# Expert stage: rows routed through HBM to units of one expert

## The chip, the cores and the metric

The kernel runs on one core of a Trainium2 chip. Its time is the device time of one execution in microseconds (us), and the median of several runs is quoted. A profile shows one execution on the engines of the core: TensorE (PE, with its weight loads as PEld), VectorE (DVE), ScalarE (ACT), GpSimd (POOL) and SyncE (SP). SP does no arithmetic here; it issues DMA transfers. POOL computes, and issues the indirect transfers.

## The reference

The program is one block of a graph network: 3,125 tokens of width 256, 50,000 edges sorted by destination.

```python
xn = layernorm(x)
x = x + gnn(xn, edges) + mix(xn)      # mix: 4 layers, linear attention and feed-forward (1,024 wide)
t = layernorm(x)
logits = t @ router_w.T                # 8 experts
probs = softmax(logits); rw, re = top_k(probs, 2); rw = rw / max(sum(rw), 1e-12)
combine = zeros(3125, 8); combine[token, re] = rw
out = t
for e in range(8):
    y = gelu(t @ w1[e] + b1[e]) @ w2[e] + b2[e]     # 256 -> 256 -> 256
    out = out + combine[:, e] * y
return x + out
```

The loop over experts multiplies every token with every expert, but `combine` is zero except for the two experts of largest logit. The change concerns this last part: from the last layer norm (`t`) to the end.

## The kernel before

Tokens are handled in tiles of 125 rows; five tiles are a group (`GT` = 625 rows), five groups are all rows. SBUF holds the residual stream X and, transposed and split, the normalised tokens FT. Every product is done in three passes of half-precision (f16) halves: a number is split into a high part (hi) and the residue (lo), and hi·hi, hi·lo and lo·hi are summed in PSUM. The helper `mm3` (L560) issues them, so nearly all products have that line. ScalarE writes hi, VectorE subtracts to get lo. Synchronisation is by semaphores written out by hand; each engine runs its own program in order, and the order of work is the order of the code.

**Start.** The first stage normalises x, stores its halves to `xn_hl` (L265) and builds the list of edge units on VectorE (L1319, L1321 are steps of it). SP then issues two index loads (L289, each behind a value loaded from SBUF, L285) and POOL the first eight indirect gathers (L446, 128 rows of 1 KB each). SP's layer loop begins with the layer's parameters PRM (L296), then weights STB (L300), and further index loads.

**Layers.** Four layers, 122 edge units in all; POOL gathers rows of neighbours while TensorE runs attention and feed-forward products. SP's queue carries weights and index loads. In the graph network after it the ScalarE, TensorE and VectorE loops run over the five groups again; x is loaded once more (QS, `in_x`).

**Last norm and logits.** For each group g VectorE runs `last_norm(g)`: the norm of five tiles into H1 (L1251), the statistics of group g+1 (L1243), the lo halves of the tokens (`tokens_lo`, L1702), the residual of group g+2 (L1696), a share of the expert weights (`mw_lo`, L1709) and the logits of group g-1 (L1714). TensorE transposes the tiles and forms logits, ScalarE writes the hi halves (FT) and expert weights (KV), POOL computes the reciprocal deviations (`rstd`, L365 to L369) and adds the tokens to X (L520), H1 being one buffer. When all five groups are done VectorE runs one chain of small dependent operations over all 25 tiles (125x200 elements each, L1753 to L1795): softmax, two largest, weights CB.

**Expert stage.** A loop of 5 groups and 8 experts, 40 steps. In each, TensorE forms the first layer `e1` (24 products of 128 rows of output with 375 or 250 columns into FFP) of the next expert between the second layer `e2` (30 products of 125x256 into TM) of the present one. ScalarE applies Gelu twice to each piece of FFP (hi half L1204, then in place L1206), VectorE forms lo (`expert_lo`, L1805) and adds the weighted output to X (`expert_out`, L1814). All operands lie in SBUF, and weights have addresses made from the loop's counter:

```python
def e2(g, e, q, tiles):
    x = g * E + e
    for j in tiles:
        ...
        mm3(TM[:TT, j % 2, :D], lambda s, k: HID[:, s, 2 * q + k, j * TT:(j + 1) * TT],
            lambda s, k: MW[:, s, ds(e * (4 * D) + (2 * D + k * D), D)], KC)
```

The bias b1 goes into the Gelu; b2 is added once per group by a product of the combine weights with the table of b2 (`combine_b2`, L882). SP stores each finished group to the output (L350).

## Time and profile before

| quantity | value |
|---|---|
| median of 3 runs | 1881.78 us (1880.83 to 1887.9) |
| span of the profiled execution | 1871.9 us |
| own device time of the profiled execution | not on the page; the median of the runs lies 9.9 us over the span |
| PE busy (matmul) | 1590.1 us, 85% of the span |
| PEld busy (weight load) | 1258.2 us, 67% |
| DVE busy | 1228.2 us, 66% |
| ACT busy | 971.9 us, 52% |
| POOL busy | 749.6 us, 40% |
| mean granted TensorE clock | 0.946 of full |

How it is read: busy shares are means over stages. The span runs from the first instruction to the last. PE and PEld overlap. On the page, `L560` is line 560 of the kernel, `out<-in` are the program's buffers, and `x5` after a group is its count. The clock is given as a share of 2.4 GHz, so 0.50 is 1.2 GHz. A wait in square brackets at the end of a timeline row says how long the engine idled ahead of it and what ended that.

### The profile page before, as it was taken

The page shows a single profiled execution, that of the slowest core. Times are in us where ns is not written, and L with a number is a line of the kernel's source. Part 1 is how long each engine was busy: PE and PEld are TensorE (multiplying, and loading weights), DVE is VectorE, ACT ScalarE, POOL GpSimd, SP SyncE. Part 2 cuts the span into 40 slices and gives each one's busy share as a digit, 9 for nine tenths or more (in the row PEclk, how much of TensorE's full clock was granted, in tenths as well). Part 3 has the DMA queues.
Part 4 walks back from the last instruction along what each step waited for, and adds up shares of the span by engine and source line. Part 5 has one row for each costly group of instructions (what it writes and reads, how often), then busy time and mean ns, then how long its engine had stood idle before and what let it go on. Part 6 is the DMA issues. An engine that isn't in the chain of part 4 may idle for free.

```text
span 1871.9 us, 41467 instructions
## 1 busy us (share of the span) xinstructions
PE 1590.1 (85%) x11687; PEld 1258.2 (67%) x11687; DVE 1228.2 (66%) x3619; ACT 971.9 (52%) x2287; POOL 749.6 (40%) x894
## 2 busy tenths in 40 slices
PE   0278799988889998869999896999897868999998
PEld 0156588876668886647888664888775656787776
DVE  4779676758866775976776595777544585555554
ACT  3765455556445564645555454456535734454443
POOL 3243666642466662356665334666432040000000
PEclk9999899999989999989999996999988957999999
DMA  3121222220122221012222102267631220000000
GB/s 99 47 61 31 75 82 81 78 56 19 37 80 81 80 78 39 28 46 82 78 78 67 34 27 59 74 81 76 62 63 60 69 73 1 14 0 14 14 14 15
DMA packets 65651, 100.62 MB, mean 54 GB/s; under 512 B 27620, under 2 KB 46578, under 8 KB 65530
## 3 DMA queue, kind: packets, MB, share of 16 engines
q0 software_dynamic: 23424, 63.99, 15.2%
q1 hardware_dynamic: 42106, 35.17, 6.4%
q8 instruction: 57, 0.93, 0.2%
q14 instruction: 64, 0.52, 0.1%
HBM read 92.72 MB, written 6.40 MB: 53 GB/s over the span
## 4 chain that ended last, share of the span: by engine, by line
PE 56%; DVE 12%; issue 9%; ACT 8%; POOL 6%; DMA 5%; DVEq 1%; ACTq 0%; SPq 0%; POOLq 0%
PE TM L560 24%; PE FFP L560 20%; PE TM L637 4%; POOL KV L446 3%; ACT FT L959 2%; DMA QS<-in_x 2%; PE TM L582 2%; PE PT L711 2%; ACT PT L961 2%; PE PT L552 2%; DMA X<-in_x 2%; POOL RS L367 1%; DVE H L1251 1%; ACT HID L1023 1%; DVE HID L1418 1%
## 5 line engine op out<-in xcount | busy, mean ns | idle before, releaser
L446 POOL DMA_INDIRECT KV<-xn_hl,IDXR x488 | 468.0, 959 | 247.1 <-issue 160.2
L560 PE MATMUL FFP<-FT,WBs 128*128 (+2 forms) x1920 | 286.1, 301 | 16.4 <-DVE FT L1258 10.6
L560 PE MATMUL TM<-WBs,HID 128*125 128x256 f16 x2400 | 286.4, 277 | 7.4 <-DVE X L1512 7.4
L560 PEld LDWEIGHTS TM<-WBs,HID 128*125 128x125 f16 x2400 | 265.7, 138 | 17.0 <-issue 10.1
L959 ACT ACTIVATE FT<-PT,PRM 128x250 f32 (+3 forms) x240 | 132.0, 550 | 244.9 <-PE PT L552 244.9
L560 PEld LDWEIGHTS FFP<-FT,WBs 128*128 128x128 f16 x1920 | 187.1, 99 | 95.9 <-DVE FT L1258 11.4
L1072 ACT ACTIVATE HID<-FFP,PRM 128x375 f16<-128x375 f32 x320 | 168.2, 526 | 138.1 <-PE FFP L560 138.0
L1532 DVE TENSOR_TENSOR HID<-FFP,HID 128x375 f16<-128x375 f32 x320 | 145.7, 478 | 57.8 <-ACT FFP L1074 57.3
L1204 ACT ACTIVATE HID<-FFP,EB 128x375 f16<-128x375 f32 (+1 forms) x160 | 83.7, 523 | 146.1 <-PE FFP L560 146.1
L1074 ACT ACTIVATE FFP<-FFP,PRM 128x375 f32<-128x375 f32 x320 | 159.5, 498 | 0.0
L560 PE MATMUL TM<-KV,HID 128*125 128x256 f16 (+1 forms) x1200 | 153.0, 275 | 5.9 <-DVE X L1836 3.7
L1512 DVE SCALAR_TENSOR_TENSOR X<-TM,X 125x256 f32 (+1 forms) x200 | 84.1, 421 | 112.3 <-PE TM L582 107.9
L560 PE MATMUL TM<-WAs,FT 128*125 128x512 f16 x600 | 145.1, 383 | 14.4 <-DVE QS L1463 13.9
L461 POOL TENSOR_TENSOR QN<-QS,RINV 125x256 f32<-125x256 f32 x100 | 59.0, 615 | 215.1 <-DVE RINV L1475 215.1
L560 PEld LDWEIGHTS TM<-KV,HID 128*125 128x125 f16 x1200 | 131.4, 136 | 19.5 <-DVE X L1814 12.0
L560 PE MATMUL FFP<-FT,KV 128*128 (+2 forms) x960 | 144.0, 300 | 0.3 <-issue 0.3
L1258 DVE TENSOR_TENSOR FT<-PT,FT 128x500 f32 (+1 forms) x132 | 77.5, 588 | 87.5 <-ACT PT L961 87.2
L1814 DVE SCALAR_TENSOR_TENSOR X<-TM,Z,X 125x256 f32 (+1 forms) x200 | 92.6, 477 | 58.8 <-PE TM L560 58.4
L637 PE MATMUL TM<-KV,OH 128*125 128x256 f16 x976 | 127.3, 274 | 2.2 <-DMA KV<-xn_hl,IDXR 1.2
L961 ACT ACTIVATE PT<-PT,PRM 128x250 f32<-128x250 f32 (+1 forms) x240 | 126.1, 525 | 0.0
L552 PE MATMUL PT<-IDF,H 125*128 125x125 f32 x290 | 52.1, 321 | 81.9 <-DVE FT L1258 42.8
L560 PEld LDWEIGHTS FFP<-FT,KV 128*128 128x128 f16 (+1 forms) x960 | 93.6, 99 | 39.7 <-issue 6.0
(224 smaller groups left out, 2773.3 us busy)
## 6 DMA issues: line engine op xcount, KB each, us to landing
STB<-in_wb SPq DMA_DIRECT2D x20, 410.0 KB, 3.3
KV<-xn_hl,IDXR POOLq DMA_INDIRECT x488, 2.8
STA<-in_wa SPq DMA_DIRECT2D x25, 205.0 KB, 3.0
WBs<-in_mw SPq DMA_DIRECT2D x5, 819.5 KB, 4.2
X<-in_x SPq DMA_DIRECT2D x5, 625.0 KB
xn_hl<-KV SPq DMA_DIRECT2D x5, 625.0 KB
QS<-in_x SPq DMA_DIRECT2D x5, 625.0 KB
out<-X SPq DMA_DIRECT2D x5, 625.0 KB
```

The lines of the kernel that those rows point to most:

```text
L446: pool.indirect_dma_start(out=GAT[:, r, c, :], out_offset=None, in_=a["xn_hl"], in_offset=bass.IndirectOffsetOnAxis(ap=IDXR[:, r, 2 * c:2 ...
L552: last = pe.transpose(PT[:, i % 2, c * 250 + t * TT:c * 250 + (t + 1) * TT], H[:, 2 * i + t, c * P:(c + 1) * P], IDF[:TT, :TT])
L560: last = pe.matmul(out, lhs(x, k), rhs(y, k), start=(k == 0 and s == 0), stop=(not more and k == chunks - 1 and s == len(PASSES) - 1))
L637: last = pe.matmul(TM[:TT, u % 2, :D], OH[:, u, c, :], GAT[:, u, c, s * D:(s + 1) * D], start=(c == 0 and s == 0), stop=(c == EC - 1 and s ...
L959: act.activation(ft(0, c, g * GT + off, w), ps, ACT.Identity, bias=bias[:, c:c + 1], scale=scale[:, c:c + 1]).then_inc(U.hi, 1)
L961: act.activation(ps, ps, ACT.Identity, bias=bias[:, c:c + 1], scale=scale[:, c:c + 1]).then_inc(U.hi, 1)
L1072: act.activation(HID[:, 0, m, off:off + w], ps, ACT.Gelu, bias=PRM[:, 8 + m:9 + m], scale=1 / W_UP).then_inc(S["g_hi"], 1)
L1074: act.activation(ps, ps, ACT.Gelu, bias=PRM[:, 8 + m:9 + m], scale=1 / W_UP).then_inc(S["g_hi"], 1)
L1204: act.activation(HID[:, 0, 2 * q + m, off:off + w], ps, ACT.Gelu, bias=EB1[:, ds(e * KC + m, 1)], scale=1 / W_UP).then_inc(S["eg_hi"], 1)
L1512: v.scalar_tensor_tensor(x, TM[:TT, j % 2, :D], scale, x, ALU.mult, ALU.add).then_inc(evac, 1)
L1532: v.tensor_tensor(HID[:, 1, m, off:off + w], FFP[:, 2 * (m % 2) + p, :w], HID[:, 0, m, off:off + w], ALU.subtract).then_inc(S["g_lo"], 1)
L1814: v.scalar_tensor_tensor(xt_, TM[:TT, j % 2, :D], CB[:, :, :].rearrange("p t e -> p (t e)")[:, ds(g * (TG * E) + e + j * E, 1)], xt_, ALU. ...
```

## The change

The expert stage no longer multiplies each row with each expert. Each token is copied to two slots in HBM, sorted by expert; units of 128 consecutive slots belong to one expert, and a unit is multiplied with that expert alone.

- **Slots in HBM.** `xd` has 25,728 slots of 258 numbers (256 values, the expert's code, the destination row): for either half of the groups (groups 0 to 2, groups 3 and 4) and each expert as many as the half has tokens. `yd` has a row for each of the two choices of each token. Unused slots need a harmless content, so SP writes all of `xd` ahead with a fill tile (`fill_rows`): one tile before the layer loop, behind a wait for `fill_ready` from POOL, then 20 stores of ten tiles in the layers' feed-forward part.
- **Routing by group.** VectorE's `route(g-1)` (13 operations: two largest logits and masks) and `place(g-1)` (8 operations: weights and slot numbers) stand inside `last_norm(g)`. TensorE forms the rank of each token within its expert with `ranks`; ScalarE writes code, destination and an exponential with `payload`. POOL's `dispatch(g)` then scatters the group's ten tile rows (five tiles, two choices) with indirect transfers. The normalised rows lie in XR, which has two halves; norm g waits until group g-2 has been scattered (`dispatched`) and added to X.
- **Unit table.** `unit_table(h)` runs once for each half on VectorE and lists, for each unit, first slot, expert number and code: 37 and 27 units, 64 in all, a number fixed in the code (the most that any routing can need).
- **Units.** After the table of the second half, TensorE runs 64 slots. In slot s it transposes the rows of unit s+2, loads the expert number of unit s+1 into a register, runs `e1(s+1)` (14 products with 128 columns, two of them the bias) and `e2(s)` (7 products with 256 columns, one of them the bias). SP loads the rows (`load_rows`, behind a register load of the first slot), ScalarE does one copy and two Gelus, VectorE forms two lo halves, the destination rows and the output YU; POOL scatters YU to `yd`. The ring has `UR` = 4 places.
- **Combining.** VectorE's `weigh` adds the two weighted rows of `yd` to X: groups 0 to 2 inside slots 44 to 58 with `yd` loaded by SP (`load_y`) between the rows of units, groups 3 and 4 after the last unit.
- **Also.** The combine chain over all tiles, `combine_b2` and the transposes of the combine weights are gone; both biases are now products with one-rows, prepared on POOL and through a small store and load (`eb_hl`).

The core of the difference (SP, POOL, TensorE, ScalarE and VectorE in turn):

```diff
+ROWW = D + 2
+HALVES = ((0, 1, 2), (3, 4))
+CAPS = tuple(-(-len(h) * GT // P) * P for h in HALVES)
+UN = tuple((2 * len(h) * GT - E) // P + E for h in HALVES)
+NU = sum(UN)
+UR = 4
...
+            sp.wait_ge(S["fill_ready"], 3)
+            fill_rows(NFILL - 1, 1)
             with sp.Fori(0, L) as l:
...
                     edges_of(l * NG + g + 1)
+                    fill_rows((l * NG + g) * FILLS, FILLS)
...
+            def load_rows(u, r):
+                start = sp.value_load(ROWT[0:1, ds(u, 1)], min_val=0, max_val=SPARE)
+                hold(sp, S["fu_lo"], B["fu_lo"] + u + 1)
+                hold(sp, S["dest"], B["dest"] + u + 1)
+                sp.dma_start(XU[:, r, :], a["xd"][ds(start, P), :]).then_inc(xu_loaded[r], 16)
+            def load_y(g):
+                sp.dma_start(YC[:, g % 2, :, :], a["yd"][ds(2 * g * GT, 2 * GT), :]
+                             .rearrange("(j p two) d -> p j (two d)", j=TG, two=2)).then_inc(yc_loaded[g % 2], 16)
...
+            load_units(9, 12)
+            sp.wait_ge(S["yu"], B["yu"] + UN[0] + UR + 2)
+            load_y(0)
+            load_y(1)
+            load_units(12, 14)
+            sp.wait_ge(S["cmb"], B["cmb"] + 2 * TG)
+            load_y(2)
+            load_units(14, NU // UR)
+            for g in HALVES[0]:
+                store_out(g)
+            for r in range(UR):
+                sp.wait_ge(yu_stored[r], FETCHED[r] + 16 * (NU // UR))
+            load_y(3)
+            load_y(4)
...
             gathers(0, range(EXTRA))
+            pool.memset(FILL[:, 0:D], 0.0).then_inc(S["fill_ready"], 1)
+            pool.memset(FILL[:, D:D + 1], -1.0).then_inc(S["fill_ready"], 1)
+            pool.iota(FILLI, pattern=[[0, 1]], base=2 * N, channel_multiplier=1).then_inc(S["fill_step"], 1)
+            pool.wait_ge(S["fill_step"], 1)
+            pool.tensor_scalar(FILL[:, D + 1:D + 2], FILLI, -1.0, 0.0, ALU.mult, ALU.add).then_inc(S["fill_ready"], 1)
...
+            def dispatch(g):
+                pool.wait_ge(S["slots"], B["slots"] + g + 1)
+                pool.wait_ge(S["pay"], B["pay"] + 2 * g + 2)
...
+                for j in range(TG):
+                    for k in range(2):
+                        t = g * TG + j
+                        pool.indirect_dma_start(
+                            out=a["xd"], out_offset=bass.IndirectOffsetOnAxis(ap=SLT[:, k, t:t + 1], axis=0),
+                            in_=XR[:, g % 2, j, :], in_offset=None).then_inc(dispatched[g % 2], 16)
...
+            def scatter(u, r):
+                pool.wait_ge(S["dest"], B["dest"] + u + UR + 1)
+                hold(pool, S["yu"], B["yu"] + u + 3)
+                pool.indirect_dma_start(
+                    out=a["yd"], out_offset=bass.IndirectOffsetOnAxis(ap=DEST[:, r:r + 1], axis=0),
+                    in_=YU[:, r, :], in_offset=None, bounds_check=2 * N - 1, oob_is_err=False).then_inc(yu_stored[r], 16)
...
+            def e1(u, r, e):
+                out = FFP[:, r, 0:2 * P]
+                pe.wait_ge(S["fu_lo"], B["fu_lo"] + u + UR + 1)
+                pe.wait_ge(S["hu_lo"], B["hu_lo"] + u + 1)
+                for m in range(KC):
+                    mm3(out[:, m * P:(m + 1) * P],
                         lambda s, k: MW[:, s, ds(e * (4 * D) + (k * D + m * P), P)],
+                        lambda s, k: FU[:, r % 2, s, k * P:(k + 1) * P], KC, more=True)
+                    last = pe.matmul(out[:, m * P:(m + 1) * P], B1P[:, ds(e * D + m * P, P)], ONE2, start=False, stop=True)
+                last.then_inc(S["e1_mm"], 1)
+            def slot(i, r, e, last=False):
+                s = i * UR + r
+                if not (last and r + 2 >= UR):
+                    turn_rows(s + 2, (r + 2) % UR, i + (r + 2) // UR)
...
+                    following = expert_of(s + 1)
+                    e1(s + 1, (r + 1) % UR, following)
+                e2(s, r, e)
...
+            pe.wait_ge(S["table_ready"], B["table_ready"] + 2)
...
+            def unit_gelu(u, r):
+                act.wait_ge(S["e1_mm"], B["e1_mm"] + u + 1)
+                act.activation(HU[:, r % 2, 0, :], FFP[:, r, 0:2 * P], ACT.Gelu, scale=1 / W_UP).then_inc(S["hu_hi"], 1)
+                act.activation(FFP[:, r, 0:2 * P], FFP[:, r, 0:2 * P], ACT.Gelu, scale=1 / W_UP).then_inc(S["hu_hi"], 1)
...
+            def last_norm(g):
+                if g >= 2:
+                    v.wait_ge(dispatched[g % 2], FETCHED[UR + (g % 2)] + 16 * 2 * TG * (g // 2))
+                    v.wait_ge(S["x_tok"], g)
+                norm(U3, g, tile_of(g), lambda j: XR[:, g % 2, j, 0:D])
...
+                if g:
+                    route(g - 1)
                 tokens_lo(g, (0, 1))
...
+                if g:
+                    place(g - 1)
                 tokens_lo(g, (2,))
...
+            def destination(u, r, q):
+                if not (isinstance(q, int) and q == 0):
+                    v.wait_ge(yu_stored[r], FETCHED[r] + 16 * q)
+                v.wait_ge(xu_loaded[r], LISTED[r] + 16 * q + 16)
+                v.tensor_scalar(DEST[:, r:r + 1], EUB[:, ds(u, 1)], XU[:, r, D:D + 1], XU[:, r, D + 1:D + 2],
+                                ALU.is_equal, ALU.subtract).then_inc(S["dest"], 1)
...
+            def slot(i, r, t=None, last=False):
+                s = i * UR + r
+                if not (last and r + 2 >= UR):
+                    rows_lo(s + 2, (r + 2) % UR)
+                    destination(s + 2, (r + 2) % UR, i + (r + 2) // UR)
+                if t is not None:
+                    weigh(t, 0, None)
+                if not (last and r + 1 >= UR):
+                    gelu_lo(s + 1, (r + 1) % UR)
+                if t is not None:
+                    weigh(t, 1, 2 * t + 1)
+                unit_out(s, r, i)
```

Three places show how the instructions of an engine stand. On SP, at the start, between the first index loads and the second ones (IDXR are indices, PRM the layer's parameters, STB weights; ISA rows are waits and address instructions), before:

```order
L289 DMA IDXR<-in_edges 128x8
L293 UNCONDITIONAL_BRANCH
L293 ISA
L296 ISA
L296 DMA PRM<-in_prm 128x20
L299 ISA
L300 ISA
L300 DMA STB<-in_wb 128x820
```

The same place now:

```order
L354 DMA IDXR<-in_edges 128x8
L360 DMA xd<-KV 128x258
L365 UNCONDITIONAL_BRANCH
L365 ISA
L368 ISA
L368 DMA PRM<-in_prm 128x20
L371 ISA
L372 ISA
L372 DMA STB<-in_wb 128x820
```

The store of the fill tile (from KV to `xd`) has come between the index loads and the loop, and PRM and STB stand behind it.

On POOL, in the last norm (VE, RS, MR are the variance, reciprocal deviation and shift of a group), before:

```order
L520 TENSOR_TENSOR X<-X,H 125x1280
L230 ISA
L365 TENSOR_SCALAR VE<-MV 125x5
L366 ISA
L367 TENSOR_TENSOR RS<-VE,EXPO 125x5
L368 REGISTER_ALU
L369 TENSOR_TENSOR MR<-MV,RS 125x5
L523 REGISTER_ALU
L523 COMPARE_AND_BRANCH
```

The same place now, written out by group (the `xd` rows are the scatters of `dispatch`):

```order
L676 TENSOR_TENSOR X<-X,Z 125x1280
L687 DMA xd<-Z 25728x258 x10
L489 TENSOR_SCALAR VE<-MV 125x5
L491 TENSOR_TENSOR RS<-VE,EXPO 125x5
L493 TENSOR_TENSOR MR<-MV,RS 125x5
L676 TENSOR_TENSOR X<-X,Z 125x1280
L687 DMA xd<-Z 25728x258 x10
```

The reciprocal deviations of a group now stand ahead of the scatters of an earlier one, ten scatters stand between two groups, and the rows are read from XR (a part of Z).

On TensorE, in the expert stage (FFP is the first layer's output, TM the second's), before, the end of one step's first layer and the second layer behind it:

```order
L560 ISA
L560 MATMUL FFP<-FT,KV 128x375 x2
L560 ISA
L560 MATMUL FFP<-FT,KV 128x375
L560 MATMUL FFP<-FT,KV 128x250 x6
L901 REGISTER_ALU
L560 MATMUL TM<-KV,HID 125x256 x6
```

Now, the end of one unit's second layer and the beginning of the next slot (PT takes the transposed rows, QN holds the table of b2):

```order
L743 ISA
L743 MATMUL TM<-KV,Z 128x256 x2
L1104 ISA
L1104 MATMUL TM<-QN,Z 128x256
L1080 MATMUL PT<-IDF,Z 128x128 x2
L1084 TENSOR_LOAD H
L1084 ISA x2
L743 ISA
L743 MATMUL FFP<-Z,KV 128x128 x2
L743 ISA
L743 MATMUL FFP<-Z,KV 128x128
L743 ISA
```

A register load (TENSOR_LOAD) stands in each slot ahead of the first layer's products, an address instruction stands ahead of nearly every one or two products, and the products are narrower.

## Rows read from the trace of the kernel before

**Rows 1.** Busy time by stretch (windows view): us, engines, clock, DMA share, GB/s.

```profile
core 0: us, PE busy (x) PEld busy (x) DVE busy (x) ACT busy (x) POOL busy (x), PEclk, DMA share, GB/s
1500.00:1550.00 50.00, 35.59 (x206) 30.53 (x206) 40.28 (x109) 17.49 (x24) 22.75 (x20) 0.50 0.21 68
1572.00:1640.00 68.00, 64.42 (x498) 51.55 (x497) 36.11 (x87) 30.37 (x71) 0.00 (x0) 1.00 0.03 10
1865.00:1871.00 6.00, 0.00 (x0) 0.00 (x0) 0.00 (x0) 0.00 (x0) 0.00 (x0) 0.69 0.30 104
```

**Rows 2.** Timeline, expert stage: start, us of it, engine, instruction, count.

```profile
1640.01 1.48 PE L560 MATMUL TM<-KV,HID 128*125 128x256 f16 x12
1641.02 0.45 ACT L1206 ACTIVATE FFP<-FFP,EB 128x250 f32<-128x250 f32 x1
1641.64 0.41 DVE L1805 TENSOR_TENSOR HID<-FFP,HID 128x250 f16<-128x250 f32 x1
...
1864.74 0.27 SPq L350 DMA_DIRECT2D out<-X  x1
```

**Rows 3.** Timeline, last norm, routing, first expert step.

```profile
1513.98 1.70 DVE L1251 TENSOR_SCALAR H<-X,RS,MR 125x256 f32 x5
...
1523.01 1.86 DVE L1709 SCALAR_TENSOR_TENSOR KV<-WBs,KV 128x1639 f32 x1
1524.79 1.70 DVE L1251 TENSOR_SCALAR H<-X,RS,MR 125x256 f32 x5
...
1550.02 3.36 PE L560 MATMUL FFP<-RW,FT 128*125 128x8 f16 x30 [0.93 <-DVE FT L1702]
...
1557.59 0.37 DVE L1776 TENSOR_TENSOR Z<-Z 125x200 f32<-125x200 f32 x1
...
1566.36 3.31 PE L560 MATMUL FFP<-FT,KV 128*128 x12
```

**Rows 4.** Timeline at the start of layer 0; transfers (KB, us to landing).

```profile
111.22 0.40 ACT L1012 ACTIVATE KV<-TM 125x256 f16<-125x256 f32 x1
...
114.14 0.94 POOL L446 DMA_INDIRECT KV<-xn_hl,IDXR  x1 [0.30 <-issue]
...
PRM<-in_prm SPq DMA_DIRECT2D x4, 10.0 KB, 2.2
```

**Rows 5.** Chain of waits (start, us), and its transfers: a 625 KB load.

```profile
1404.28 7.38 DMA QS<-in_x
...
QS<-in_x SPq DMA_DIRECT2D x5, 625.0 KB
```

**Rows 6.** Chain of waits, list building on VectorE.

```profile
65.71 0.19 DVE SEG L1319
65.92 0.20 DVE HID L1321
```

**Rows 7.** POOL's timeline and transfers: indirect gathers.

```profile
604.08 0.95 POOL L446 DMA_INDIRECT KV<-xn_hl,IDXR  x1 [0.30 <-issue]
605.33 0.95 POOL L446 DMA_INDIRECT KV<-xn_hl,IDXR  x1 [0.30 <-issue]
...
KV<-xn_hl,IDXR POOLq DMA_INDIRECT x488, 2.8
```

**Rows 8.** Chain of waits and transfers: SP's first index load.

```profile
97.31 0.66 SPq L285
98.50 5.58 DMA IDXR<-in_edges
...
IDXR<-in_edges SPq DMA_DIRECT2D x122, 4.0 KB, 1.8
```

**Rows 9.** TensorE's timeline; one line's own durations (ns, least/median/most).

```profile
427.33 0.71 PE L698 MATMUL FFP<-IDF,HID 128*125 128x128 f32 x5
...
439.91 1.84 PE L711 MATMUL PT<-KV,HID 125*128 125x128 f16 x30
...
L698 PE MATMUL FFP<-IDF,HID x200: 271/272/374, 110.1 to 1127.9; 128*125 128x128 f32 x100
```

More of the change, by code:

```diff
@@ L529, in _ @@
+            with pool.Fori(0, NU // UR) as i:
+                for r in range(UR):
+                    scatter(i * UR + r, r)
         @block.tensor
@@ L855, in _, with ranks @@
             turn_r(1, 1)
+            def ranks(g):
+                h = 0 if g in HALVES[0] else 1
+                t0 = HALVES[h][0] * TG
+                out = FFP[:TT, 1, 0:TG * E]
+                pe.wait_ge(S["ss"], B["ss"] + g + 1)
+                if g:
+                    pe.wait_ge(S["slots"], B["slots"] + g)
+                s0 = g * TG + 1 + h
+                pe.matmul(out, ONESH[:, 0:TT], SS[:, s0 - 1:s0 + TG - 1, :].rearrange("p t e -> p (t e)"), start=True,
+                          stop=False, skip_group_check=True)
+                for i in range(2, TG + (s0 - h - 1 - t0)):
+                    lost = max(0, i - (s0 - h - 1 - t0) - 1)
+                    pe.matmul(out[:, lost * E:], ONESH[:, 0:TT],
+                              SS[:, s0 + lost - i:s0 + TG - i, :].rearrange("p t e -> p (t e)"), start=False, stop=False,
+                              skip_group_check=True)
+                pe.matmul(out, LT, SS[:, s0:s0 + TG, :].rearrange("p t e -> p (t e)"), start=False, stop=True,
+                          skip_group_check=True).then_inc(S["rank_mm"], 1)
+                if g == HALVES[h][-1]:
+                    for t in range(t0, (g + 1) * TG):
+                        last = pe.matmul(FFP[:, 2, 0:E], ONESH, SS[:, t + 1 + h, :], start=(t == t0),
+                                         stop=(t == (g + 1) * TG - 1))
+                    last.then_inc(S["cnt_e"], 1)
@@ L942, in _ @@
+            e1(0, 0, expert_of(0))
+            with pe.Fori(0, NU // UR - 1) as i:
+                e = expert_of(i * UR)
+                for r in range(UR):
+                    e = slot(i, r, e)
+            i = NU // UR - 1
+            e = expert_of(i * UR)
+            for r in range(UR):
+                e = slot(i, r, e, True)
         @block.scalar
@@ new lines, in slot @@
+            def slot(s, r, last=False):
+                if not (last and r + 2 >= UR):
+                    act.wait_ge(S["e1_mm"], B["e1_mm"] + s + 1)
+                    rows_hi(s + 2, (r + 2) % UR)
+                if not (last and r + 1 >= UR):
+                    if not (isinstance(s, int) and s == 0):
+                        act.wait_ge(S["e2_mm"], B["e2_mm"] + s)
+                    unit_gelu(s + 1, (r + 1) % UR)
+            rows_hi(0, 0)
+            rows_hi(1, 1)
+            unit_gelu(0, 0)
@@ L1226, in _ @@
+            for r in range(UR):
+                slot(r, r)
+            with act.Fori(1, NU // UR - 1) as i:
+                for r in range(UR):
+                    slot(i * UR + r, r)
+            for r in range(UR):
+                slot(NU - UR + r, r, True)
         @block.vector
@@ L1858, in _, with rows_lo @@
[L1858 to L1864 removed]
+            v.wait_ge(S["moe_consts"], 14)
+            for g in range(NG):
+                last_norm(g)
+            route(NG - 1)
+            place(NG - 1)
+            unit_table(1)
+            def rows_lo(u, r):
+                v.wait_ge(S["fu_hi"], B["fu_hi"] + u + 1)
+                v.tensor_tensor(FU[:, r % 2, 1, :], PT[:, r % 2, 0:2 * P], FU[:, r % 2, 0, :], ALU.subtract).then_inc(S["fu_lo"], 1)
@@ new lines, in _ @@
+            v.wait_ge(S["x_tok"], NG + 1)
+            rows_lo(0, 0)
+            destination(0, 0, 0)
+            rows_lo(1, 1)
+            destination(1, 1, 0)
+            gelu_lo(0, 0)
+            T0 = (UN[0] + UR + 3) // UR
+            for r in range(UR):
+                slot(0, r)
+            with v.Fori(1, T0) as i:
+                for r in range(UR):
+                    slot(i, r)
+            for i in range(T0, NU // UR):
+                for r in range(UR):
+                    t = (i - T0) * UR + r
+                    slot(i, r, t if t < len(HALVES[0]) * TG else None, i == NU // UR - 1)
@@ L1867 @@
+            for t in range(len(HALVES[0]) * TG, NT, TG):
+                for j in range(TG):
+                    weigh(t + j, 0, None)
+                for j in range(TG):
+                    weigh(t + j, 1, 2 * t + j + 1)
 def kernel(**inputs):
```

543 lines of the change are left out of this document (295 added, 248 removed).

## The prediction

> **What bounds the kernel now.** I read the stages first: busy time and granted clock by stretch [rows 1]. In the expert stage TensorE is busy for 64.4 of 68 us at a clock of 1.00, with VectorE and ScalarE at about half: TensorE is the bound there. In the stage ahead of it, where the last norm runs and logits are formed, TensorE is busy for 35.6 of 50 us, but at a clock of 0.50, and VectorE is the fuller engine with 40.3 of 50. Then the timeline gives the borders: the expert stage runs from its first full step at 1566.4 to the last output store at 1864.7 [rows 2, 3], 298 us, for 25,000 token rows (8 experts times 3,125), and the span ends 7 us later at 1871.9. The median of the runs is 1881.8, 9.9 us over the span; I work in the span and add that at the end. A measurement of this kernel tells about 0.5% from no change.
>
> The change cuts the expert rows from 25,000 to 64 x 128 = 8,192. What it pays for this lies in five places; times below are on the clock of the trace before.
>
> **1. Start, +8 us.** SP now waits for `fill_ready` ahead of the layer loop, and PRM is the first load behind that wait. POOL makes the fill rows after its eight first gathers, the last of which starts at 114.1 and takes 0.94 [rows 4]. Four small POOL operations (estimate: 1.0 us), two issues of about 0.3 on SP (the last store's took 0.27 [rows 2]) and a landing of 2.2 [rows 4] bring PRM at 119. ScalarE asks for it just ahead of the copy that ran at 111.2 [rows 4], and the whole of layer 0 stands behind ScalarE there: +8 (6 to 10). The 20 other fills (1.3 MB each) lie beside the feed-forward part, behind the index loads on SP; I cost them at nothing, since each takes 4 to 7 us when spread over the 16 engines (625 KB take 7.4 us [rows 5], and a transfer of that kind fills 0.30 of the engines [rows 1]), and the gathers are a group ahead. Without that cover it is at most 20 x 5 us.
>
> **2. The last norm, from 10.8 us a group to 24 to 28.** A group step was 10.8 us, norm to norm (1513.98 to 1524.79 [rows 3]). Each now carries the routing of the group before, 13 + 8 small chained VectorE operations. Such operations come every 0.21 us in the list building [rows 6]: +4.4, and about 0.8 for the rank products on TensorE. So `place` ends 10.8 + 5.2 - 2.3 (the residue behind it, of which the 1.86 split [rows 3] is the bulk) = 13.7 us into a step; in group 3, which has no residual left to add, about 10.4. Only then can POOL scatter the ten tile rows of that group. Indirect transfers start every 1.25 us [rows 7], and one lands 2.8 us after its issue [rows 7]: 0.2 + 9 x 1.25 + 2.8 = 14.3. Norm g writes the half of XR from which group g-2 was scattered, so from g = 2 on VectorE waits for that landing, and everything in the step waits behind VectorE: norm 1 at 1514.0 as before, norm 2 at 1514.0 + 13.7 + 14.3 = 1542.0, norm 3 at 1570.2 (13.9 + 14.3), norm 4 at 1594.9 (10.4 + 14.3). The scatter of rows to HBM is not in the trace; below, it could be as cheap as the POOL time alone (0.95 + 0.3), above, as dear as a queued 4 KB transfer, 5.6 [rows 8]. I take the gather's 2.8, the nearest row; both ends move this term by under 10 us.
>
> Group 4 then needs 8 us to its tokens, 3.4 + 0.2 for the logits at the low clock [rows 3], 2.8 + 0.2 for the route, 1.2 for ranks, 1.9 for `place` and 4.3 for the unit table (four operations over 320 columns, by the 0.37 of 200 columns [rows 3] about 0.5 each, and eleven of 0.21): the first unit can run at 1617. POOL, however, still has the scatters of groups 3 and 4 in its queue, 25 us from 1602.5: the first unit's output leaves at 1627.6 and lands at 1630.6. VectorE's `destination` of unit 4 waits for that, and the lo half of unit 3 is queued behind it. The flow of units therefore starts at 1631 with slot 2, against 1566 before.
>
> **3. The unit flow, 2.4 us a slot.** TensorE: two transposes (five in 0.71 us, of which the last takes 0.27, so 0.11 each [rows 9]), 0.22; twelve products and two bias products with 128 columns; seven with 256. Thirty with 128 columns take 1.84 [rows 9], 0.056 each at the full clock; twelve with 256 take 1.48 [rows 2], 0.11 each. So 14 x 0.056 = 0.78, and 7 x 0.11 = 0.77. Here, though, the weights' address comes from a register, with an address instruction ahead of nearly every one or two products, so the 128-column ones could cost from 0.056 to 0.11 each: 0.78 to 1.53; I take 1.05, nearer the pitch at 128 columns. The expert's number is loaded from SBUF by TensorE's own sequencer. SP's such load took 0.66 [rows 8]; some is covered by products still in the array: 0 to 0.75, I take 0.35. Sum 2.4, ends 1.8 and 3.3. VectorE (four operations, 0.41 or less [rows 2]) and ScalarE (three of 0.45 [rows 2]) have under 1.6 and hide. Next to it runs a loop of two slots: output of unit s-2 (0.4), hand-over to POOL (0.2), landing (2.8), `destination` (0.2), lo half and output of unit s (0.8): 4.4 / 2 = 2.2 a slot. The two are close; TensorE sets the pace by a little. 61 slots x 2.4 = 146, +4 for the first slots at half clock, which is the level that [rows 1] shows for the stage ahead.
>
> The Trainium skill, page "DMA: Bandwidth & Descriptors", section "Anatomy of one DMA — SWDGE (gpsimd) path", says that most of the fixed cost of such a transfer is the confirmation that its last byte was written, and that this is heaviest into HBM. The gathers of the trace write SBUF, so no row here shows it. If it added 1 us, as an estimate, the loop would be 2.7 a slot and the total about 18 us more; the sum goes by the 2.8.
>
> **4. Combine of the first half inside the flow, +20 us.** At slot 41 SP issues two loads of 1.28 MB with 125 partitions each. A load of 625 KB of that shape lands in 7.4 us [rows 5], and such a transfer fills 0.30 of the 16 DMA engines [rows 1]. So one takes about 13 us, two about 24. The rows of unit 48 and later are queued behind them on SP's queue; a 4 KB index load behind a 625 KB store landed after 5.6 us where 1.8 is usual [rows 8], so a later transfer does not overtake. Unit 48's rows, wanted four to five slots later (11 us), come about 13 us late; the 30 `weigh` operations (0.42) on the two-slot loop add 6 to 7.
>
> **5. End, +38 where 7 were.** Last output and its scatter 3.6, two loads of 1.28 MB 24.3, ten `weigh` operations 3.8, a 625 KB store about 6.6.
>
> **Sum.** 1631 + 146 + 4 + 20 + 38.5 = 1839.5, and 8 for the start: a span of 1848, 24 us under 1871.9. The median then is 1881.8 - 24 = 1858.
>
> **Rivals.**
> - **Units at half clock (slower).** A unit is short and waits on transfers. For it: the 0.50 of [rows 1] with TensorE busy for 71% of the stretch. Against: products there have 8 columns or are transposes, here 128 and 256. Price: 0.44 + 1.57 + 1.54 + 0.35 = 3.9 a slot, 61 x 1.5 = 91 more: 1949. It decides from a slot of 2.8, where the gain is gone. The Trainium skill, page "TensorE: Matmul & The Clock Gate", section "HAM oscillation — how this bites in real kernels", tells of this: short matmul bursts between DMA waits fall back to the low clock again and again. The sum above goes by the 1.00 of the expert stage.
> - **A dear slot at full clock.** Every product at 0.11 and the whole register load exposed, 3.3 a slot, or a scatter that lands after 5 us, (1.6 + 5) / 2 = 3.3: 61 x 0.9 = 55 more, 1913. The bound of a product is where 256 columns stand, so it can't be excluded.
> - **A cheaper path.** 1.8 to 2.0 a slot (address instructions hidden, register load covered; the loop is then the bound unless writes land in 2 us) and loads that do not hold up unit 48: 25 + 13 less, with some less at the end: 1815.
> - **The rows are not cut.** Excluded: the count of units is fixed in the code, whatever the routing.
>
> **How the numbers follow.** Forecast (1830 to 1890) 0.50, cheaper path 0.20, dear slot 0.17, half clock 0.13. Faster by over 0.5% means under 1872.4: 0.20 + 0.50 x 0.76 = 0.58. Within 0.5%, to 1891.2: 0.10 of the forecast and 0.05 of the dear slot, 0.15. Slower: 0.27. The range of 1800 to 1925 leaves out the half clock and the far end of the cheaper path. The likeliest case's own range is 1830 to 1890.
>
> **What would show it.** PRM issued at about 117 and ScalarE idle 8 us at 111; VectorE waiting for the landing of POOL's scatters ahead of norms 2, 3 and 4, with 24 to 28 us from norm to norm; units every 2.4 us at a clock of 1.00; a gap of over 10 us near unit 48; TensorE done 38 us before the end. I am wrong on the pace if a slot takes over 2.8 us or under 2.1, on the routing if the norms wait for something else, and on the sign if the clock of the unit stage is near 0.5.

## The result, and the profile after

The changed kernel takes 1936.32 us (median of 4 runs, 1934.54 to 1944.05) where the kernel before takes 1882.05: a ratio of 1.0275, with a 95% interval of 1.0243 to 1.0308. It is slower, and outside the stated range. The profiled execution took 1944.05 us with a span of 1942.3. Executions of one kernel spread by some 20 us, and the longer ones show the lower mean clock: of 13 of the kernel before, the shortest took 1868.72 us at 0.950, the longest 1888.98 at 0.933.

The view by stretch of the changed kernel, with the columns of [rows 1]:

```profile
1520.00:1550.00 30.00, 16.12 (x80) 13.29 (x81) 25.88 (x74) 10.67 (x16) 11.38 (x11) 0.50 0.18 57
1550.00:1580.00 30.00, 7.48 (x46) 6.31 (x46) 11.15 (x39) 3.16 (x5) 16.50 (x14) 0.50 0.25 71
...
1700.00:1750.00 50.00, 38.66 (x329) 28.27 (x327) 20.90 (x58) 15.03 (x44) 13.62 (x14) 0.93 0.24 71
...
1909.00:1930.00 21.00, 0.00 (x0) 0.00 (x0) 4.05 (x10) 0.00 (x0) 0.00 (x0) 0.50 0.32 119
```

In the unit stage (third row) the clock is 0.93, but TensorE is busy for 38.7 of 50 us where it was for 64.4 of 68 [rows 1]. In the last row, the end, VectorE alone works a little and 0.32 of the DMA engines are busy.

The places that the prediction named, by the starts of VectorE's norms, of its unit outputs (64, those of units 2 and 3 and the last stand here) and of what stands at the start of layer 0:

```profile
119.94 0.39 ACT L1206 ACTIVATE KV<-TM 125x256 f16<-125x256 f32 x1 [7.93 <-DMA PRM<-in_prm]
...
1538.69 1.70 DVE L1447 TENSOR_SCALAR Z<-X,RS,MR 125x256 f32<-125x256 f32 x5
...
1572.85 1.70 DVE L1447 TENSOR_SCALAR Z<-X,RS,MR 125x256 f32<-125x256 f32 x5 [17.44 <-DMA xd<-Z]
...
1607.59 1.71 DVE L1447 TENSOR_SCALAR Z<-X,RS,MR 125x256 f32<-125x256 f32 x5 [17.30 <-DMA xd<-Z]
...
1637.90 1.70 DVE L1447 TENSOR_SCALAR Z<-X,RS,MR 125x256 f32<-125x256 f32 x5 [11.61 <-DMA xd<-Z]
...
1680.69 0.41 DVE L2061 TENSOR_SCALAR Z<-TM 128x256 f32<-128x256 f32 x1
1682.72 0.42 DVE L2061 TENSOR_SCALAR Z<-TM 128x256 f32<-128x256 f32 x1 [0.77 <-PE TM L1104]
...
1905.17 0.42 DVE L2061 TENSOR_SCALAR Z<-TM 128x256 f32<-128x256 f32 x1 [0.87 <-PE TM L1104]
```

ScalarE idles 7.93 us for PRM; norms 2, 3 and 4 wait for the scatters (DMA xd<-Z), 34.2, 34.7 and 30.3 us from norm to norm where [rows 3] have 10.8. The output of unit 2 starts at 1680.69, that of unit 3 at 1682.72. All these waits were named. The size of the first was right; the steps between norms were forecast at 24 to 28 us. The chain of waits through one slot and the turn of TensorE's loop (a turn comes after every fourth slot; "issue" is time in which TensorE waits for nothing but its own program):

```profile
1721.06 0.22 PE PT L1080 x2
1721.28 0.55 issue
1721.83 0.60 PE FFP L743 x6
1722.43 0.12 PE FFP L1095
1722.55 0.53 PE FFP L743 x6
1723.08 0.12 PE FFP L1095
1723.20 0.08 issue
1723.28 0.84 PE TM L743 x6
1724.13 0.11 PE TM L1104
1724.23 0.92 issue
1725.15 0.43 PE PT L1080 x2
1725.59 0.67 issue
```

A slot is TensorE alone: transposes 0.22, the register load 0.55, e1 1.37 and e2 0.95, with 0.08 between: 3.2. At the turn 0.92 more stands idle, and the load 0.67. From unit 3 to unit 41 (1816.78) this gives 134.1 / 38 = 3.53 us a slot.

### The profile page after: what moved, and what is told of

Read it like the earlier page. It is cut to its first block, busy times and chain, and to the rows that moved or that the text cites. A ratio compares the mean times of both kernels' runs of the same rounds, so it can differ in the third digit from the quotient of the medians.

```text
span 1942.3 us, 41427 instructions
## 1 busy us (share of the span) xinstructions
PE 1489.5 (77%) x10994; PEld 1164.3 (60%) x10995; DVE 1203.6 (62%) x3644; ACT 899.5 (46%) x2163; POOL 886.2 (46%) x1031
## 4 chain that ended last, share of the span: by engine, by line
PE 46%; DVE 12%; DMA 11%; issue 11%; POOL 10%; ACT 8%; DVEq 1%; SPq 1%; ACTq 0%; POOLq 0%
PE TM L743 18%; PE FFP L743 14%; POOL KV L570 4%; PE TM L820 4%; POOL xd L687 2%; PE TM L765 2%; DMA QS<-in_x 2%; PE PT L894 2%; ACT FT L1153 2%; ACT PT L1155 2%; DMA yd<-Z 2%; DMA X<-in_x 2%; PE PT L735 1%; POOL RS L491 1%; DMA FT<-yd 1%
## 5 line engine op out<-in xcount | busy, mean ns | idle before, releaser
L743 PE MATMUL FFP<-FT,WBs 128*128 (+2 forms) x1920 | 286.9, 302 | 21.1 <-DVE FT L1454 10.8
L704 POOL DMA_INDIRECT yd<-Z x64 | 62.3, 974 | 168.1 <-DVE Z L2061 90.4
L820 PEld LDWEIGHTS TM<-KV,OH 128*125 128x125 f16 x976 | 110.8, 137 | 7.3 <-issue 4.8
L743 PEld LDWEIGHTS TM<-WAs,FT 128*125 (+1 forms) x600 | 78.7, 139 | 57.6 <-issue 14.0
L743 PE MATMUL FFP<-Z,KV 128*128 128x128 f16 x768 | 81.5, 241 | 34.5 <-issue 28.1
L735 PE MATMUL PT<-IDF,H 125*128 125x125 f32 x240 | 40.0, 303 | 87.6 <-DVE FT L1454 52.4
L743 PE MATMUL TM<-M,FT 128*125 128x256 f16 x600 | 96.9, 303 | 7.8 <-DVE M L1814 7.7
L1591 DVE TENSOR_SCALAR OH<-IOTA,LOC 128x125 f16<-128x125 f16 x488 | 93.8, 275 | 5.1 <-DVE LOC L1585 0.7
```

What stands on the lines that cost most here:

```text
L704: pool.indirect_dma_start(out=a["yd"], out_offset=bass.IndirectOffsetOnAxis(ap=DEST[:, r:r + 1], axis=0), in_=YU[:, r, :], in_offset=None, ...
L743: last = pe.matmul(out, lhs(x, k), rhs(y, k), start=(k == 0 and s == 0), stop=(not more and k == chunks - 1 and s == len(PASSES) - 1))
L820: last = pe.matmul(TM[:TT, u % 2, :D], OH[:, u, c, :], GAT[:, u, c, s * D:(s + 1) * D], start=(c == 0 and s == 0), stop=(c == EC - 1 and s ...
L1591: last = v.tensor_scalar(OH[:, u, c, :], IOTA[:, :], LOC[:, u, c:c + 1], None, ALU.is_equal)
```

## The experiments

Spans of single profiled executions differ by up to 17 us in the layers alone, so most of the runs, which are single executions, are read by the stretch that the edit touches; the times between VectorE's outputs (unit 3 to 41 for the slot, 41 to 63 for the part with the combine, and the last output to the span's end) carry the verdicts. Of the changed kernel they are 3.53 a slot, 88.4 and 37.1 us.

**One expert number for all units.**

```diff
-                    following = expert_of(s + 1)
+                    following = only      # loaded once, ahead of the loop
```

> TensorE loads one expert's number once, ahead of the unit loop, and uses it for all 64 units (so all units use the weights of one expert; the output differs). Address instructions stay. Theory A (TensorE's own program sets the pace: in each slot it stands idle 0.55 to 0.63 us behind the register load, and at the loop's turn 0.92 and 0.67): a slot falls from 3.53 to about 2.8 us, the span by 40 to 45 us. Theory B (the two-slot loop through VectorE, POOL and the write to HBM sets the pace): slot stays at 3.4 to 3.5, span within 8 us of 1942.

Measured: 1892.46 us; a slot takes 2.30 us. Most address instructions of the products had gone from TensorE's loop too, since the addresses stay in registers: 28 in 60 us (1700 to 1760), about one a slot, where the changed kernel has 168 in 50. What the expectation said of them is wrong, and the slot fell below its 2.8. Theory A holds, but the run takes away loads and addresses together. What is left is the loop through VectorE and POOL. VectorE there (timeline):

```profile
1721.28 0.27 DVE L2051 TENSOR_SCALAR Z<-H,Z 128x1 uint32 x1 [1.82 <-DMA yd<-Z]
1721.47 0.41 DVE L2056 TENSOR_TENSOR Z<-FFP,Z 128x256 f16<-128x256 f32 x1
1721.80 0.42 DVE L2062 TENSOR_SCALAR Z<-TM 128x256 f32<-128x256 f32 x1
```

The destination (L2051) waits 1.82 us for a scatter's landing in every second slot; outputs come in pairs, 1.2 and 3.4 us apart. The prediction gave 4.4 for the pair, 4.6 was measured. In this loop the clock is 1.00, e1 takes 0.78 and e2 about 0.77: the low ends of the prediction's prices.

**The expert a constant.**

```diff
-            only = expert_of(0)
+            only = 0      # and addresses written as constants
```

> As the run with one load, but the expert is a constant, so weights have fixed addresses and no register load or address instruction of the expert is left on TensorE. If address instructions make the 128-column products dear (0.083 to 0.09 us where the trace of before has 0.061 each for thirty), e1 falls from 1.27 to about 0.85 and e2 from 0.95 to 0.8, the slot to 2.2 to 2.3 us: span some 75 us under 1942. If the price lies in the products themselves (weights change with each product), slot as in the run with one load, 2.8. If the loop through POOL takes over, 2.3 to 2.8 with VectorE waiting for the write's landing.

Measured: 1877.28 us, 2.29 us a slot: no change against one load, as in both the loop through POOL sets the pace and TensorE's program differs by one address instruction a slot. Of the 15 us between them 13.9 lie ahead of the last norm. So this run does not tell address instructions from loads.

**Four buffers for the normalised rows.**

```diff
-                if g >= 2:
-                    v.wait_ge(dispatched[g % 2], ...)
+                if g >= 4:
+                    v.wait_ge(dispatched[0], ...)
```

> The normalised rows have four buffers instead of two, so norms 2 and 3 wait for no scatter and norm 4 for that of group 0. Theory C (norms wait for the scatters of the group two before, 17.4, 17.3 and 11.6 us): those waits go, a step is 13 to 15 us, POOL's 50 scatters follow one another at 1.49 us (75 us from 1553.6) and the first unit's output leaves near 1632 instead of 1668.99: the span falls by 35 to 45 us. Rival D (the scatters themselves slow down when they follow without a pause, or tokens and logits at the low clock set the step): gain under 20 us.

Measured: 1893.91 us. From norm 0 to the output of unit 2 it takes 120.0 us (1510.38 to 1630.35), before this edit 152.5 (1528.15 to 1680.69): 33 us less, just under theory C's 35 to 45; the rest of the 50 us by which the span fell lies ahead of norm 0, where the edit changes nothing. The waits for scatters go. The steps are 16.7, 18.2 and 21 us, not 13 to 15: norm 3 now waits for POOL, whose reciprocal deviations stand in its queue behind ten scatters (timeline of VectorE):

```profile
1555.76 4.54 DVE L1451 TENSOR_SCALAR Z<-X,RS,MR 125x256 f32<-125x256 f32 x5 [2.92 <-POOL MR L495]
```

**Fills issued by ScalarE, none on SP.**

```diff
-                    fill_rows((l * NG + g) * FILLS, FILLS)     # SP
+                    fill_rows((l * NG + g) * FILLS, FILLS)     # ScalarE, ahead of gelu(n)
```

> The fills of the slots are issued by ScalarE instead of SP, and nothing on SP waits for the fill tile. Start: layer 0's PRM is issued at about 102 instead of 117, 8 us less for certain. Layers 1 to 3: theory E (index loads and weights stand behind 1.3 MB fills in SP's queue, so that gathers come late): the 14 us that layers 2, 3 and the stage behind them are longer than before go, in all 20 to 23 us off the span. Rival F (fills take transfer time from the gathers wherever they are issued from): only the 8 us of the start, 6 to 10 in all.

Measured: 1935.52 us. PRM was issued at 101.78 instead of 117.21. From there to the first load of x behind the layers it took 1296.4 us, against 1288.0 in the changed kernel and 1280.5 before; but in the changed kernel layer 0 goes on 2.7 us behind PRM, in the other two only some 9 us behind it. Counted from ScalarE's first copy behind its wait for PRM (110.91, 119.94 and 111.22) the layers take 1287.3, 1285.3 and 1271.4 us: the run gains the 9 us of the start and nothing behind it. POOL waits for index loads for 26.0 us, against 19.1 in the changed kernel and 9.2 before. Theory E falls: another queue does not help.

**One register load of five numbers for four slots.**

```diff
-                e = expert_of(i * UR)
+                es = experts_of(i * UR, UR + 1)      # used in the four slots
```

> TensorE loads the expert numbers of four slots with one register load of five values at the top of its loop instead of one value per slot and one more at the loop's turn; address instructions of the products stay as they are (in the run with one load for all units the program kept the addresses in registers, so both had gone there: its expectation, which said that they stay, was wrong on this). If the register loads are the price (0.55 to 0.63 us idle in each slot, 0.92 and 0.67 at the turn): a slot falls from 3.53 to 2.8 to 2.9 us, the units' flow by 40 us. If the address instructions are the price and the loads only stand where TensorE would wait for them: a slot stays above 3.2, the flow gains under 15 us.

Measured: 1925.60 us, 3.16 us a slot: between the two theories. By the chain most slots without a load take 1.8 to 2.8 us, but the turn holds TensorE for 2.35 us (chain: `1729.04 2.34 issue`), and the granted clock falls behind it: six products of e2 then take 1.46 instead of 0.84, the first slot 3.3 to 3.5 us, and the clock of the stretch is 0.86. Much of the price of the loads stays, gathered in one place.

**The yd loads in two pieces.**

```diff
+                for lo, hi in ((0, 112), (112, TT)):
+                    sp.dma_start(YC[lo:hi, g % 2, :, :], rows[lo:hi])...
```

> Each load of yd rows (125 partitions, 1.25 MB) is issued as two, of 112 and 13 partitions. Theory G (a transfer of 125 partitions is spread over few of the 16 DMA engines, 0.30 of them are busy in the last 40 us): the two loads at the end take 12 us instead of 22, the end 26 instead of 37 us, and the gap of 13.2 us between the outputs of units 45 and 46 shrinks under 7; 15 to 20 us in all. Theory H (the rows of 2 KB or HBM set the rate): end and gap stay within 3 us.

Measured: 1918.86 us. The end falls from 37.1 to 28.4 us, the part with the combine from 88.4 to 78.4, and the gap of 13.2 us ahead of unit 46 is gone (one of 7.0 stands three units earlier). Theory G holds. The row of the end's loads by stretch, beside that of the changed kernel's 0.32 and 119 GB/s:

```profile
1893.50:1905.50 12.00, 0.00 (x0) 0.00 (x0) 4.05 (x10) 0.00 (x0) 0.00 (x0) 0.50 0.87 208
```

The Trainium skill, page "DMA: Bandwidth & Descriptors", section "Why a DMA increments its semaphore by 16 and not by 1", says that a transfer is spread over the largest number of engines, at most 16, that divides the slowest dimension of both its sides. By that rule, as an estimate, 125 partitions go over 5 of the 16 engines, a share of 0.31, and 112 over all of them. The 0.32 agrees with the first, and the 0.87 lies near the second.

**Destinations formed late**, on top of one register load for all units.

```diff
-                    destination(s + 2, (r + 2) % UR, i + (r + 2) // UR)
...
+                destination(s, r, i)
                 unit_out(s, r, i)
```

> On top of the run with one register load: VectorE forms the destination of a unit's rows just ahead of that unit's output, not two slots earlier, so that the wait for a scatter's landing closes a loop of four slots instead of two. If that two-slot loop (pairs of 1.2 and 3.35 us, VectorE waiting 1.8 us for the landing) sets the pace there: a slot falls from 2.28 to 1.9 to 2.0 us, TensorE's own work, 11 us over slots 4 to 41. If the rows of later units, whose loads wait for the destination, come late instead: no gain, and TensorE waits for the loads.

Measured: 1899.27 us, 2.56 us a slot, slower than 2.30. The second possibility came: the rows' loads are issued later, and TensorE waits for them in each slot:

```profile
1717.49 0.44 PE L1080 MATMUL PT<-IDF,Z 128*128 128x128 f32 x2 [0.61 <-DMA Z<-xd]
```

**Combinations.** These compute all outputs; each stands against several executions of the kernel before.

> All outputs computed. Four buffers of rows (33 us less in the last norm), the fill tile waited for behind PRM (8 less), one register load for four slots (40 less or under 15), and the yd loads in two pieces (15 to 20 less, or nothing): 1936 - 33 - 8 - 40 - 15 = 1840 by the theories so far, 45 us under the kernel before; by their rivals 1936 - 33 - 8 - 10 = 1885, no different from it.

Measured: 1862.38 us against 1879.85, ratio 0.9923 (0.9892 to 0.9954): faster than the kernel before by under 1%, and less than the theories' sum, since the register load gave 14 us, not 40 (3.17 a slot).

> All outputs computed. The first combination with the destinations formed just ahead of a unit's output. In slots 4 to 41 TensorE's own program sets the pace there (2.0 to 2.5 us and a turn of 5 to 6), so no change in these. From slot 42 on the landing of a scatter takes up to 6.6 us beside the yd loads and closes the two-slot loop: theory B (that loop matters there) says 8 to 15 us less than 1862. If instead rows of later units come late because their loads wait for the destination: no gain or up to 10 us more.

Measured: 1875.31, ratio 0.9971 (0.9942 to 1.0001): 3.44 us a slot. Late destinations lose here too.

> All outputs computed. As the second combination, with the fills in the attention part and each output store issued as two, of 112 and 13 partitions. By theory F' 5 to 10 us less than the second combination, by its rival the same or more; the stores at the end are worth 3 us if a transfer of 125 partitions is spread over few engines. 1840 to 1850 if all hold.

Measured: 1866.43, ratio 0.9931 (0.9903 to 0.9958), short of the 1840 to 1850; 3.43 a slot, as it has the late destinations too.

**Fills in the attention part.** The edit moves `fill_rows` behind `load_wb(l, g)`.

> The 20 fills of 1.3 MB stand on SP behind the weight loads of the layers' attention part, where POOL has no gathers to make, and not behind the index loads of the feed-forward part; the fill tile is waited for behind PRM. Theory F' (the fills delay the index loads and gathers that run at the same time, whoever issues them; with fills on ScalarE the first load of x after the layers came 15.6 us later than before all the same): from PRM of layer 0 to that load it takes 1280.5 us as in the kernel before, where the changed kernel took 1288 and the run with fills on ScalarE 1296. Rival: the weight loads now come late behind the fills and the layers lose as much, 1288 or more.

Measured: 1917.60 us, 1278.5 us from PRM to the load of x. By itself this looks like theory F', and POOL waits 12.7 us for index loads instead of 19.1, but the third to fifth combinations, with the same layers, took 1282, 1292 and 1288. A single execution does not settle it.

**Register loads without the bounds check.**

```diff
-                return pe.value_load(EIDX[0:1, ds(u, 1)], min_val=0, max_val=E - 1)
+                return ...(EIDX[0:1, ds(u, 1)], ..., skip_runtime_bounds_check_because=...)
```

> The changed kernel with TensorE's register loads as they are (one value in each slot and one more at the turn), but without the bounds check that follows each (two instructions, 0.15 and 0.02 us long on its sequencer by the trace). Theory K (the sequencer stands at the check until the value has come; without it the load runs beside the products ahead): the idle time before e1 falls from 0.6 to under 0.3 us, a slot from 3.53 to 3.1. Rival M (the load itself blocks the sequencer, and the check costs only its own 0.17 us): a slot falls by 0.2 to 3.3, the flow by 10 to 13 us.

Measured: 1927.27 us, 3.21 us a slot: 0.32 less, which lies between K (3.1) and M (3.3). The idle time ahead of e1 is 0.26 to 0.56 us, not 0.55 to 0.67. Four slots with their turn hold five loads, so the check is about 0.26 us of each load's price (4 x 0.32 / 5), somewhat under half of it.

> All outputs computed. Four buffers of rows, fills in the attention part, one load of five expert numbers for four slots without the bounds checks (ten instructions, 0.8 us, at each turn of the loop that took 2.35 us), yd loads and output stores in two pieces, destinations where the changed kernel has them. By theory K and by M the turn falls to 1.5 us or less: 12 us under the first combination for this, 3 for the stores and 0 to 10 for the fills: 1835 to 1850, that is a ratio of 0.976 to 0.985 to the kernel before. If the turn stays at 2.35, 1855.

Measured: 1834.29 us (1829.28 to 1842.69) against 1885.86, ratio 0.9727 (0.9692 to 0.9762): 2.81 us a slot, 68.5 for the part with the combine, 25.3 at the end. This version beats both kernels. Its chain in a slot without a load, and the turn behind it:

```profile
1704.81 0.22 PE PT L1084 x2
1705.03 0.39 PE FFP L747 x6
1705.42 0.12 PE FFP L1101
1705.55 0.50 PE FFP L747 x6
1706.05 0.15 PE FFP L1101
1706.20 0.08 issue
1706.28 0.84 PE TM L747 x6
1707.12 0.11 PE TM L1110
1707.23 1.30 issue
```

The slot is 2.4 us where the one with fixed addresses needs 0.22 + 0.78 + 0.77 = 1.8: 0.6 is the price of the address instructions at the full clock. It is a price of TensorE's program, not of the products: behind a stretch at the lower clock, in which the program gets ahead of the products, a slot with the same instructions takes 1.77 us (1714.62 to 1716.39). The turn is 0.9 to 1.3 us instead of 2.35.

> All outputs computed. As the fourth combination, with one expert number loaded in each slot (no check) instead of five at the turn. Theory K: loads hide beside products, so this is as fast as the fourth combination or up to 10 us faster. Rival M: a load blocks for 0.45 us in each slot, so it is 10 to 20 us slower than the fourth.

Measured: 1858.19 us, ratio 0.9856 (0.9822 to 0.9891), 3.23 a slot, 24 us slower than the fourth. A load in each slot still holds TensorE up at the full clock: rival M, for the load itself.

**The fills alone, on the kernel before.**

```diff
+                    fill_rows((l * NG + g) * FILLS, FILLS)      # in the kernel before; nothing reads xd
```

> The kernel before with the fills alone: the fill tile is made on POOL and xd is filled by 21 stores on SP at the places where the changed kernel has them, except that PRM does not wait for the tile; xd is read by nobody. The prediction costed these fills at nothing (beside other work). If they delay index loads and gathers: 1 to 16 us slower than the kernel before, 8 by the middle of the single looks. If the spread of single looks (1273 to 1296 us from PRM of layer 0 to the first load of x behind the layers, 1280.5 in the kernel before) is the spread of any kernel from run to run: within 3 us of the kernel before.

Measured: 1889.07 us against 1885.38, ratio 1.0027 (1.0003 to 1.0051): the fills cost 5 us (0.6 to 9.6). POOL waits for index loads there as in the changed kernel (view of waits, of the kernel with fills alone and then of the changed one):

```profile
POOL KV L463 <- DMA IDXR<-in_edges: 18.4, 2, 12.4
```

```profile
POOL KV L570 <- DMA IDXR<-in_edges: 18.8, 2, 12.3
```

The kernel before waits 4.2 us for an index load in these layers. So 14 us more of waiting on POOL stand beside 5 us more of time; that the gathers' lead makes up for the rest is not shown.

## Why the prediction was wrong

By its own steps, in the span (predicted 1848, measured 1942.3, 94 us apart):

| step | predicted | measured | apart |
|---|---|---|---|
| start, PRM | +8 | +7.9 | 0 |
| layers and graph network up to norm 1 | 0 | +16.8 | 17 |
| norm 1 to norm 4 | 80.9 | 99.2 | 18 |
| norm 4 to the output of unit 2 | 36.1 | 42.8 | 7 |
| unit 2 to the last output | 170 | 224.5 | 54 |
| end | 38.5 | 37.1 | -1 |

**The unit flow** is the step that failed most: the term of 2.4 us a slot was mis-sized, 3.53 by measure, beyond the 2.8 at which the prediction called its pace wrong. From unit 3 to unit 41 that is 43 us, and the same price in the 22 slots of the part with the combine 25 more; the combine itself (9 less) and the 4 us added for the low clock take some back. That TensorE sets the pace was right; that it does so by a little was not: the loop of two slots needs 2.3 a slot (run with one load).

The parts of the slot: the products themselves cost the low end (1.8 us by the run with one load). Address instructions cost 0.6 where the choice of 1.05 for e1 left 0.27. The register load costs 0.55 to 0.67 where 0.35 was taken from a range of 0 to 0.75; the run without the check puts somewhat under half of it on the check. The turn of the loop, with a second register load, was not in the sum at all: 1.1 us in four slots. The rest is the clock, which falls behind the turn's pause (1.00 from 1715.37 to 1726.26, 0.60 from 1727.7 to 1732.0, a mean of 0.93 where 1.00 was taken).

This is the rival called the dear slot by its price, and by half of its mechanism: the register load stands exposed, but the 128-column product itself was cheap. The register load was read from the trace of SP ([rows 8], 0.66), and that row was right; taking half of it as covered was the error. Covered it is only where the products are slow: in the slot at the lower clock no time stands idle between the transposes (1729.10, 0.43) and e1 (1729.53).

The slot alone does not make the sign. The runs with one expert have 2.3 us a slot, less than the forecast, and took 1892.46 and 1877.28 us, about as long as the kernel before: the other rows of the table add up to 41 us, more than the 24 that were forecast as gain.

**The combine inside the flow** was predicted at 20 us. Against 22 slots of 3.53 the 88.4 us hold only 11 more; the dearer slot leaves less of it to be seen, and the mean clock of this part is 0.86. The gap is where it was named: ahead of the output of unit 46 TensorE waits 9.94 us for the rows of unit 48 behind the two yd loads.

```profile
1841.31 0.69 PE L1080 MATMUL PT<-IDF,Z 128*128 128x128 f32 x2 [9.94 <-DMA Z<-xd]
```

**The last norm** waits for what was named, and the run with four buffers shows it: 33 us go. The size missed in the scatters: their pitch is 1.49 us instead of the gathers' 1.25 of [rows 7], and the first scatter ahead of norms 2 and 3 takes 2.9 us:

```profile
1553.65 2.95 POOL L687 DMA_INDIRECT xd<-Z  x1 [6.53 <-DVE Z L1965]
1556.91 1.20 POOL L687 DMA_INDIRECT xd<-Z  x1 [0.30 <-issue]
...
1568.87 1.19 POOL L687 DMA_INDIRECT xd<-Z  x1 [0.30 <-issue]
```

It is not being first that makes a scatter long. VectorE begins its split of expert weights (1.85 us) at 1553.56, and in the run with four buffers the tenth scatter of a group takes 2.79 us (1551.12), beside the same split at 1550.98. Norm 2 starts 4.0 us after the last scatter begins; the prediction had 2.8, after the gathers. The Trainium skill's rule that was weighed there (page "DMA: Bandwidth & Descriptors", section "Anatomy of one DMA — SWDGE (gpsimd) path": the confirmation of the last byte is heaviest into HBM) went with an estimate of 1 us more, and the size agrees here. The units' scatters into HBM do not bear it out as the cause: one of 128 rows lands 2.8 us after its start at the beginning of the flow and 2.1 at its end. Eight pitches at 0.24 more, 2.0 for the long scatter and 1.2 for the landing make the 5 us that were missing ahead of norms 2 and 3 (3.5 ahead of norm 4). The routing itself ends 1.3 to 2.1 us later than forecast in each step: one small operation of it takes 2.6 to 2.8 us instead of 0.2, beside POOL's addition of tokens. Twenty scatters at 1.49 instead of 1.25 are also 5 of the 7 us between norm 4 and the output of unit 2.

**Layers.** The fills were costed at nothing; by the run with the fills alone they cost 5 us. The other 12 us of the profiled execution are not explained by any edit: from PRM to the load of x, the same layers took 1273 to 1290 us in executions of kernels that share them. The granted clock goes along: from 120 to 1380 us it is 0.96 in the two shortest of these (1273 and 1276 us), 0.95 in the changed kernel (1288) and 0.94 in the longest (1290). Which of the two causes the other is not shown.

**The 9.9 us over the span** that the prediction added were no constant. A run's own time is 1.8 us over its span (1944.05 to 1942.3); the other 8.1 us are the distance of the profiled execution of before to the median of its kernel. That of the changed kernel lies 7.7 us above its median. So the rows above add up to 94 us, where the predicted and the measured median are 78 apart.

**Half clock** did not come: 0.93 from unit 3 to unit 41, 0.86 in the part with the combine.

## What to carry to other kernels

A stage cut into many small units is priced by what each unit costs its own sequencer (register loads, their checks, addresses from registers, the loop's turn), and that price is not in the busy time of the engine: look for "issue" in the chain of waits. Count the turn of the loop as well. Load such numbers in groups ahead of a loop and leave out checks that a clamp already guarantees. Cut transfers of 125 partitions into a part that all DMA engines share and a rest, and give rows that leave by slow scatters as many buffers as fit.

## What the runs showed of the hardware that was not expected

- One register load of one value holds TensorE for 0.55 to 0.67 us in a slot, and the two instructions of its bounds check are some 0.26 of that (3.53 to 3.21 us a slot without them, at five loads in four slots); five values in one load at the loop's turn hold it for 2.35 us with checks, for 0.9 to 1.3 without.
- Addresses from registers cost 0.6 us for 21 products at the full clock, while products with fixed addresses and 128 columns take 0.056 us each. Both prices, of loads and addresses, vanish where the products lag behind the program: no idle time ahead of e1 at 1729.53, a slot of 1.77 us at 1714.62 in the fourth combination.
- An indirect scatter of 125 rows occupies POOL for 1.19 us, one of 128 rows of 1 KB for 0.97 and a gather for 0.95; a scatter of 125 rows that began with a 1.85 us operation on VectorE took 2.7 to 3.0 us, whether first, eighth or tenth of its group.
- Loads of 1.25 MB with 125 partitions used 0.32 of the DMA engines (119 GB/s), the same loads as 112 and 13 partitions 0.87 (208 GB/s).
